# Mixture-of-experts layer inside a fused transformer kernel: the routing weights are multiplied into the hidden units by GpSimd, and the down projections add up in PSUM

## The chip, the cores and the metric

The kernel runs on one core of one Trainium2 chip. The metric is the device time of one execution in microseconds (us), and the median over several executions is compared. Each core has a matrix engine (TensorE, PE in the profile), a vector engine (VectorE, DVE), an activation engine (ScalarE, ACT), a general engine (GpSimd, POOL) and a queue engine (SyncE, SP) which here only issues DMAs. All of them run their own instruction streams in order and wait for each other by semaphores.

## The reference

Two transformer layers are applied to x of shape (32, 256, 128), 32 sequences of 256 tokens. The part that the change touches is the feed-forward block of the first layer, a dense mixture of 8 experts. With `x` the normalised input of the block, shape (B, T, D) = (32, 256, 128):

```python
weights = _routing_weights(x, Wr, temperature)        # (B, T, 8), per token
gate = jnp.einsum('btd,edi->beti', x, Wg)             # 8 experts, 128 inner units each
up = jnp.einsum('btd,edi->beti', x, Wu)
h = jax.nn.silu(gate) * up
e_out = jnp.einsum('beti,eid->betd', h, Wd)
out = jnp.einsum('bte,betd->btd', weights, e_out)     # weighted sum over the experts
```

The whole is `x += attention0; x += experts; x += attention1; x += fp4_ffn`, each on a layer-normalised x. The two attentions have 16 heads of 8 features each. The last block quantises activations and weights to a 4-bit grid in blocks of 16.

## The kernel before

Everything for one sequence (256 tokens, two tiles of 128, index `t`) is a pipeline of stages, and a body of the loop works on several sequences at once. In body `i` the stages are named by their sequences: `nx = i+1` (query and key projection of attention 0, row maxima), `a0 = i` (attention 0, routing), `f0 = i-1` (experts), `a1 = i-2` (attention 1), `t1 = i-3` (end of attention 1, gate and up of the last block), `f1 = i-4` (end of the last block). The body runs for i from -2 to 35. The programs of the five engines are written out by hand: each engine has its own `body(i)`, and the order of the calls in it is the order of its instructions.

A body of TensorE has two halves. In the first, for p = 0 to 9, stand `scores0(a0, p)` (head pair p of attention 0, p < 8), then `ups(f0, p)` for p < 4 and `downs(f0, p - 4)` for p = 4 to 7, then `values(a0, ...)` at odd p from 3 on, with pieces of the other stages between. In the second half stand the `max_scores(nx, h)` of 16 heads (the row maxima of the next sequence), mixed with `scores1(a1, p)`, `values(a1, ...)` and the projections, then `gates(a0, ...)`.

Attention operands reach their layout (8 features of 16 heads stacked on 48 partitions, in bfloat16 parts) by DMA within SBUF. SyncE does this in `stack(a, n)` at L313: 12 DMAs of 64 KB each (L321, L322), and one more of 24 KB for a0 (L325). `stack("a1", a1)` waits for `parts_ready`, which VectorE's `split` (L926 to L938) sets. `stack("a0", nx)` follows it in the queue and waits also until the last `scores0(a0, 7)` of the body is done (L317). `max_scores(nx, 0)` waits until all 13 have landed (L403).

The experts: `ups` writes the up projections to the PSUM pair SC[0], `hidden(n, u)` on VectorE multiplies two experts' units by the silu of the gates into `hg` (L1072), which is feature by token, `[128, 8, 256]`. `downs(n, u)` multiplies hg of token tile t by Wd, one PSUM result of 128x128 for each of four experts (L524), and `combine(n, u)` on VectorE adds them up: eight fused multiply-adds per token tile, each result times its token's routing weight (L1088). The routing weights `wts` are token by expert, `[128, 2, 8]`, made by `route_weights` at the very end of the body before (L1065).

GpSimd masks the exponentials of attention 0 in the first half (`mask_exp`, L1246), does `keep_x2` (L1272) at p = 4 and `apply_norm(3)` (L1225 to L1232) at p = 5, and squares the probabilities of attention 1 in the second half (L1262).

Of the kernel before, what the change touches and what calls it, by code (L numbers as in the profile page):

```python
# [72 lines left out]
def build(nc, B, x, wq0, wk0, wv0, bq0, bk0, bv0, wo0, bo0, wg, wu, wd, wr, temp,  # L73
          wq1, wk1, wv1, wo1, slopes, power, fg, fu, fd, out):
    ctx = ExitStack()
    with ctx:
# [91 lines left out]
        wts = sb("wts", [P, TT, E])  # L168
        experts_work = work[:, len(pair) * PAIR_COLS:].rearrange("p (s c) -> p s c", s=2)
# [62 lines left out]
        s_comb = sem("f0_unit_added")  # L232
# [51 lines left out]
        def _(sp):  # L284
# [46 lines left out]

            def store(n):
                sp.wait_ge(f1_y, count(n))
                settle(sp)
                sp.dma_start(out[n].rearrange("(t p) d -> p t d", p=P), y[:]).then_inc(stored, 16)

            def body(i):
                nx, a0, f0, a1, t1, f1 = i + 1, i, i - 1, i - 2, i - 3, i - 4
                if active(a1):
                    stack("a1", a1)  # L340
                if active(nx):
                    stack("a0", nx)
                if active(i + 2) and not (isinstance(i, int) and i + 2 == 0):
                    load_x(i + 2)
                if active(nx):
                    stack_max(nx)
                if active(f1):
                    store(f1)
# [5 lines left out]
        def _(pe):  # L354
# [84 lines left out]
            def scores1(n, p):  # L439
                if p == 0:  # L440
                    pe.wait_ge(at["a1", "rows_landed"], 16 * count(n, 12))
                    pe.wait_ge(at["a0", "p_exp"], count(n + 2, PAIRS))
                elif p == 1:
                    pe.wait_ge(x_ready[2], count(n + 1, 2))
                else:
                    pe.wait_ge(s_g, count(n, PAIRS, p - 1))
                scores("a1", n, p, (p + 1) % 2)
# [68 lines left out]
            def downs(n, u):  # L516

                t, half = u // 2, u % 2
                if u < 2:
                    pe.wait_ge(s_h, count(n, 4, 3 + u))  # L520
                else:
                    pe.wait_ge(s_comb, count(n, 4, u - 1))
                for e in range(4 * half, 4 * half + 4):
                    last = mm(SC[0][:, half, (e % 4) * D:(e % 4 + 1) * D], hg[:, e, t * P:(t + 1) * P], Wd[:, e, :],  # L524
                              start=True, stop=True)
                last.then_inc(s_down, 1)
# [277 lines left out]
        def _(dve):  # L804
# [106 lines left out]
            def norm(i, n):  # L911

                if i == 0:
                    dve.wait_ge(x_loaded, 16 * count(n))
                else:
                    dve.wait_ge(x_ready[i], count(n, 2 if i == 2 else 1))
# [86 lines left out]
            def residual(a, n):  # L1003
                dve.wait_ge(at[a, "projected"], count(n))
                src = MB[:, 0:TT * D].rearrange("p (t d) -> p t d", d=D)
                if a == "a0":
                    dve.wait_ge(xb_ready, count(n))

                    dve.wait_ge(x_ready[2], count(n - 1, 2))
# [5 lines left out]
            F0 = 16 + 8  # L1015
# [15 lines left out]
            def route_weights(n, st):  # L1031
# [33 lines left out]
                st.mark(V_.tensor_tensor(wts[:], wexp[:], wsum[:, :, None].to_broadcast([P, TT, E]), ALU.mult))  # L1065
# [8 lines left out]
            acc_step = sem("f0_acc_step")  # L1074
            acc = sb("f0_acc", [P, TT, D])

            def combine(n, u, between):

                t, half = u // 2, u % 2
                dve.wait_ge(s_down, count(n, 4, u + 1))  # L1080
                if u == 0:
                    dve.wait_ge(f0_step, count(n, F0))
                for e in range(4 * half, 4 * half + 4):
                    if e > 0:
                        dve.wait_ge(acc_step, count(n, TT * (E - 1), t * (E - 1) + e))
                    if e == E - 1:
                        dve.wait_ge(x2_copied, count(n - 1))
                    ins = V_.scalar_tensor_tensor(X[2][:, t, :] if e == E - 1 else acc[:, t, :], SC[0][:, half, (e % 4) * D:(e % 4 + 1) * D],  # L1088
                                                  wts[:, t, e:e + 1], X[1][:, t, :] if e == 0 else acc[:, t, :], ALU.mult,
                                                  ALU.add)  # L1090
                    if e < E - 1:
                        ins.then_inc(acc_step, 1)
                    else:
                        ins.then_inc(x_ready[2], 1)
                    next(between, None)

                if half == 0:
                    dve.wait_ge(acc_step, count(n, TT * (E - 1), t * (E - 1) + 4))
                else:
                    dve.wait_ge(x_ready[2], count(n, 2, t + 1))  # L1100
                dve.sem_inc(s_comb, 1)  # L1101
# [24 lines left out]
            def body(i):  # L1126
# [27 lines left out]
                if active(f0):  # L1154
                    combine(f0, 0, none)
                if active(t1):
                    residual("a1", t1)
                    norm(3, t1)
                if active(f0):
                    combine(f0, 1, quant_h)  # L1160
                run(quant_h)
                if active(f0):
                    for u in (2, 3):
                        combine(f0, u, quant_x)
                run(quant_x)
# [33 lines left out]
        def _(pool):  # L1199
# [66 lines left out]

            def keep_x2(n):
                pool.wait_ge(x_ready[2], count(n, 2))
# [17 lines left out]
            def body(i, square):  # L1286
                nx, a0, f0, a1, t1, f1 = i + 1, i, i - 1, i - 2, i - 3, i - 4
                for p in range(PAIRS):
                    if active(a0):
                        mask_exp(a0, p)  # L1290
                    if active(a1) and p == 4:
# [61 lines left out]
```

## Time and profile before

| | |
|---|---|
| time of three executions | 2453.46, 2460.47, 2462.17 us |
| median | 2460.47 us |
| the profiled execution's own time | 2456.04 us |
| its span, first to last instruction | 2454.3 us |
| busy share of the span | PE 68%, DVE 68%, ACT 54%, POOL 48% |
| mean granted TensorE clock | 0.805 |
| DMA | 63.86 MB, 127651 packets, mean 26 GB/s |

No engine is busy all the time, so what counts is which wait ends last in each body. The stretch from 1025 to 1096 us of the profile is one body in the middle of the run and is read below. In the program's names in the profile `work` is the buffer that holds hg, the silu of the gates and the probabilities; `sc`, `max_scores`, `mm_b` and `ot` are the PSUM tiles.

### The profile page before, as it was taken

The numbers are of one execution on the slowest core, as the hardware profiler recorded it, in microseconds if no ns is written. First come the engines' busy times: TensorE is split into PE (matmuls) and PEld (weight loads), VectorE is DVE, ScalarE is ACT, GpSimd is POOL, SyncE is SP. The second block draws the span as 40 slices with busy tenths as digits, with TensorE's granted clock in tenths as the row PEclk, the third lists the DMA queues.
The fourth block names the chain that finished last, engine by engine and source line by source line (L and its number), as shares of the span: only waits on it lengthen the run. The fifth ranks groups of instructions, "written<-read, shape, count | busy, mean of one in ns | idle before, by whom it ended". The sixth has DMA issues, their size and how long they took to land.

```text
span 2454.3 us, 42151 instructions
## 1 busy us (share of the span) xinstructions
PE 1670.1 (68%) x12299; PEld 1136.8 (46%) x12299; DVE 1678.3 (68%) x4439; ACT 1315.4 (54%) x2090; POOL 1167.0 (48%) x1424
## 2 busy tenths in 40 slices
PE   0677767777677677766766776676677666667654
PEld 0344445454444445444444554444455444444422
DVE  5356677776676777667677766767776776677633
ACT  0125555656555565655555555555555555556553
POOL 2124445555554455455445555544555554445442
PEclk9777788887787888788888877778887888889765
DMA  3112222211222221122222112222211222221110
GB/s 63 19 17 29 30 30 31 28 21 21 25 28 31 30 27 21 21 25 28 31 31 29 22 21 23 28 31 31 29 22 21 23 30 28 31 29 16 16 16 7
DMA packets 127651, 63.86 MB, mean 26 GB/s; under 512 B 8556, under 2 KB 127116, under 8 KB 127500
## 3 DMA queue, kind: packets, MB, share of 16 engines
q1 hardware_dynamic: 127598, 63.24, 23.2%
q8 instruction: 24, 0.39, 0.1%
q14 instruction: 29, 0.23, 0.0%
HBM read 6.97 MB, written 4.19 MB: 5 GB/s over the span
## 4 chain that ended last, share of the span: by engine, by line
PE 38%; DVE 15%; DMA 14%; SPq 12%; issue 10%; ACT 9%; POOL 0%; DVEq 0%; ACTq 0%; POOLq 0%
DMA QS_a<-QS_a 13%; SPq L322 6%; SPq L321 5%; PE mm_b L534 5%; PE ot L462 5%; PE sc L427 4%; PE sc L503 4%; PE sc L524 4%; PE max_scores L408 3%; DVE work L982 2%; PE max_scores L411 2%; DVE mparts L969 2%; DVE mx L957 2%; PE mm_b L552 2%; PE sc L428 2%
## 5 line engine op out<-in xcount | busy, mean ns | idle before, releaser
L1246 POOL TENSOR_SCALAR_AFFINE_SELECT work<-work 128x512 f32<-128x512 f32 x512 | 351.6, 689 | 964.7 <-ACT work L689 493.7
L957 DVE TENSOR_REDUCE mx<-max_scores 128x3 f32<-128x384 f32 x512 | 276.6, 551 | 371.2 <-PE max_scores L411 370.9
L1262 POOL TENSOR_TENSOR work<-work 128x768 f32<-128x768 f32 x256 | 376.3, 1470 | 21.3
L408 PE MATMUL max_scores<-causal,identb 128*128 128x256 bf16 x512 | 173.8, 339 | 266.1 <-DMA QS_a<-QS_a 242.2
L427 PE MATMUL sc<-QS_a,KS_a 96*128 96x256 bf16 x1024 | 265.3, 312 | 105.8 <-DMA KS_a<-qkp_a 50.2
L689 ACT ACTIVATE work<-sc 128x768 f32<-128x768 f32 x256 | 209.6, 819 | 207.9 <-PE sc L428 207.9
L982 DVE SCALAR_TENSOR_TENSOR work<-sc,work 128x768 f32<-128x768 f32 x256 | 243.7, 952 | 83.7 <-ACT work L704 68.8
L696 ACT ACTIVATE work<-sc,mhalf 128x768 f32<-128x768 f32 x256 | 230.4, 900 | 66.0 <-PE sc L428 66.0
L462 PE MATMUL ot<-work,V_a 128*32 128x256 f32 (+1 forms) x4096 | 247.7, 365 | 10.1 <-POOL work L1246 5.4
L428 PE MATMUL sc<-QS_a,KS_a 96*128 96x128 bf16 x1024 | 228.8, 243 | 0.0
L704 ACT ACTIVATE work<-work 128x768 f32<-128x768 f32 x256 | 215.7, 843 | 8.2
L702 ACT ACTIVATE work<-work 128x768 f32<-128x768 f32 x256 | 216.8, 847 | 4.2
L408 PEld LDWEIGHTS max_scores<-causal,identb 128*128 128x128 bf16 x512 | 60.8, 119 | 330.5 <-issue 227.5
L427 PEld LDWEIGHTS sc<-QS_a,KS_a 96*128 96x128 bf16 x1024 | 109.9, 107 | 217.0 <-DVE work L982 76.9
L661 ACT COPY xT<-mm_b 128x256 f32<-128x256 f32 x96 | 35.7, 372 | 289.9 <-PE mm_b L377 289.5
L524 PE MATMUL sc<-Wd,work 128*128 128x128 f32 x1024 | 145.0, 285 | 46.7 <-DVEq L1101 46.7
L411 PE MATMUL max_scores<-KS_a,QS_a 96*128 96x256 bf16 x512 | 173.0, 338 | 0.0
L503 PE MATMUL sc<-xT,Wg 128*128 128x256 f32 x512 | 171.6, 494 | 0.0
L462 PEld LDWEIGHTS ot<-work,V_a 128*32 128x32 f32 x4096 | 115.1, 118 | 119.9 <-issue 49.3
L513 PE MATMUL sc<-xT,Wu 128*128 128x256 f32 x512 | 143.3, 403 | 33.7 <-DVE work L1072 24.9
L534 PE MATMUL mm_b<-WguT,xT 128*128 128x352 f32 x256 | 143.9, 654 | 12.8 <-ACT fur L732 7.8
L524 PEld LDWEIGHTS sc<-Wd,work 128*128 128x128 f32 x1024 | 125.9, 194 | 54.5 <-DVEq L1101 53.4
(178 smaller groups left out, 3708.3 us busy)
## 6 DMA issues: line engine op xcount, KB each, us to landing
QS_a<-qkp_a SPq DMA_DIRECT2D x384, 64.0 KB
KS_a<-qkp_a SPq DMA_DIRECT2D x384, 64.0 KB
x_in<-in_x SPq DMA_DIRECT2D x32, 128.0 KB, 2.1
out<-y SPq DMA_DIRECT2D x32, 128.0 KB, 1.8
QS_a<-QS_a SPq DMA_DIRECT2D x32, 24.0 KB
QS_a<-mT SPq DMA_DIRECT2D x32, 24.0 KB
Wg<-in_wg SPq DMA_DIRECT2D x1, 512.0 KB
Wu<-in_wu SPq DMA_DIRECT2D x1, 512.0 KB
```

Source lines behind the costliest of these rows:

```text
L408: mm(diag, identb[:], causal[:, None, :].to_broadcast([P, 2, P]), start=True, stop=False, skip_group_check=True)
L427: mm(o[:, 0:T], k[:, h, 0:P], q[:, h, :], start=True, stop=True)
L428: last = mm(o[:, T:BLK], k[:, h, P:T], q[:, h, 0:P], start=True, stop=True)
L462: last = mm(o[:, 0:cols], V[a][:, t, h, :], src, start=g % 2 == 0 and t == 0, stop=g % 2 == 1 and t == 1, tile_position=(0, c), skip_group ...
L503: last = mm(o, Wg[:, e, :], xT[1][:], start=True, stop=True)
L524: last = mm(SC[0][:, half, (e % 4) * D:(e % 4 + 1) * D], hg[:, e, t * P:(t + 1) * P], Wd[:, e, :], start=True, stop=True)
L534: mm(MB[:, 0:FH], xT[3][:, t * P:(t + 1) * P], WguT[:, g, :], start=True, stop=True).then_inc(f1_up, 1)
L696: A(r, SC[(p + 1) % 2][:, :, 0:BLK], ACT.Abs, bias=mhalf[:, 0:1]).then_inc(s_abs, 1)
L957: V_.tensor_reduce(mx3[:, h, :], MX[:, h % 2, 0:BLK].rearrange("p (b k) -> p b k", k=P), AX.X, ALU.max).then_inc(s_max_read, 1)
L982: V_.scalar_tensor_tensor(PT["a1"][p % RING1][:], SC[(p + 1) % 2][:, :, 0:BLK], 0.5, rcp[p % RRING][:], ALU.max, ALU.mult).then_inc(s_g, 1)
L1246: return G.affine_select(out=z, in_=z, compare_op=ALU.is_ge, fill=fill, base=0, pattern=[[0, 2], [0, 2], [1, P]], channel_multiplier=-1)
L1262: ins = G.tensor_tensor(z[:], z[:], z[:], ALU.mult)
```

## The change

The multiplication by the routing weights moves ahead of the down projection. SyncE writes wts (8 KB) to a buffer in DRAM, waits until it is there, and reads it back to all 128 partitions, 8 KB each, into the new tile `wts_all` (`spread_weights`). GpSimd's `weigh(n, u)` multiplies each pair of experts in hg, in place, by the weights of its tokens; it stands after `mask_exp` at p = 2 to 5. `downs(n, u)` takes two experts and both token tiles, and adds all eight experts up in one PSUM result per tile. `combine(n)` is one addition of the residual, and it stands after the quantisation of the last block, where `combine`'s multiply-adds had been spread between the quantisation's steps.

```diff
+        wts_all = sb("wts_all", [P, T, E])
+        wts_dram = nc.dram_tensor("wts_dram", [T, E], FP32).ap()
...
+            def spread_weights(n):
+                sp.wait_ge(s_wts, count(n))
+                settle(sp)
+                sp.wait_ge(s_weighed, count(n - 1, 4))
+                settle(sp)
+                sp.dma_start(wts_dram.rearrange("(t p) e -> p t e", p=P), wts[:]).then_inc(wts_kept, 16)
+                sp.wait_ge(wts_kept, 16 * count(n))
+                settle(sp)
+                sp.dma_start(wts_all[:].rearrange("p t e -> p (t e)"),
+                             wts_dram.rearrange("t e -> (t e)").partition_broadcast(P)).then_inc(wts_landed, 16)
...
                 if active(nx):
                     stack_max(nx)
+                if active(a0):
+                    spread_weights(a0)
                 if active(f1):
                     store(f1)
...
                 elif p == 1:
-                    pe.wait_ge(x_ready[2], count(n + 1, 2))
+                    pe.wait_ge(x_ready[2], count(n + 1))
...
             def downs(n, u):
-                t, half = u // 2, u % 2
-                if u < 2:
-                    pe.wait_ge(s_h, count(n, 4, 3 + u))
-                else:
-                    pe.wait_ge(s_comb, count(n, 4, u - 1))
-                for e in range(4 * half, 4 * half + 4):
-                    last = mm(SC[0][:, half, (e % 4) * D:(e % 4 + 1) * D], hg[:, e, t * P:(t + 1) * P], Wd[:, e, :],
-                              start=True, stop=True)
+                if u == 0:
+                    pe.wait_ge(s_h, count(n, 4))
+                pe.wait_ge(s_weighed, count(n, 4, u + 1))
+                for e in (2 * u, 2 * u + 1):
+                    for t in range(TT):
+                        last = mm(SC[0][:, t, 0:D], hg[:, e, t * P:(t + 1) * P], Wd[:, e, :], start=e == 0, stop=e == E - 1)
                 last.then_inc(s_down, 1)
...
-                st.mark(V_.tensor_tensor(wts[:], wexp[:], wsum[:, :, None].to_broadcast([P, TT, E]), ALU.mult))
+                dve.wait_ge(wts_kept, 16 * count(n - 1))
+                V_.tensor_tensor(wts[:], wexp[:], wsum[:, :, None].to_broadcast([P, TT, E]), ALU.mult).then_inc(s_wts, 1)
...
-            def combine(n, u, between):
... (16 multiply-adds per sequence, with their waits)
+            def combine(n):
+                dve.wait_ge(s_down, count(n, 4))
+                dve.wait_ge(x2_copied, count(n - 1))
+                V_.tensor_tensor(X[2][:], SC[0][:, :, 0:D], X[1][:], ALU.add).then_inc(x_ready[2], 1)
...
-                if active(f0):
-                    combine(f0, 0, none)
                 if active(t1):
                     residual("a1", t1)
                     norm(3, t1)
+                run(quant_h)
+                run(quant_x)
                 if active(f0):
-                    combine(f0, 1, quant_h)
-                run(quant_h)
-                if active(f0):
-                    for u in (2, 3):
-                        combine(f0, u, quant_x)
-                run(quant_x)
+                    combine(f0)
...
+            def weigh(n, u):
+                pool.wait_ge(wts_landed, 16 * count(n))
+                pool.wait_ge(s_h, count(n, 4, u + 1))
+                settle(pool)
+                z = hg[:, 2 * u:2 * u + 2, :]
+                G.tensor_tensor(z, z, wts_all[:, :, 2 * u:2 * u + 2].rearrange("p t e -> p e t"),
+                                ALU.mult).then_inc(s_weighed, 1)
...
                         mask_exp(a0, p)
+                    if active(f0) and 2 <= p < 6:
+                        weigh(f0, p - 2)
```

The remaining edits turn the waits on two `x_ready[2]` counts per sequence into waits on one.

## Rows read from the trace of the kernel before

**Rows 1.** The page's first line.
```profile
span 2454.3 us, 42151 instructions
```

**Rows 2.** The waits: engine and line, whom it waited for, us in total, times, longest.
```profile
PE max_scores L408 <- DMA QS_a<-QS_a: 242.2, 31, 9.9
...
SPq L273 <- PE sc L428: 78.5, 31, 6.1
```

**Rows 3.** Timeline of SyncE's queue: start, us of the issue, line, transfer.
```profile
1024.89 0.75 SPq L330 DMA_DIRECT2D QS_a<-mT  x1
...
1036.75 0.69 SPq L321 DMA_DIRECT2D QS_a<-qkp_a  x1
...
1047.38 0.62 SPq L321 DMA_DIRECT2D QS_a<-qkp_a  x1
...
1055.70 1.08 SPq L325 DMA_DIRECT2D QS_a<-QS_a  x1
...
1095.87 0.75 SPq L330 DMA_DIRECT2D QS_a<-mT  x1
```

**Rows 4.** Two stretches: busy us by engine, granted clock, DMA share, GB/s.
```profile
1028.00:1037.50 9.50, 8.52 (x67) 6.30 (x66) 6.66 (x12) 8.33 (x16) 1.94 (x3) 1.00 0.00 0
1037.50:1064.50 27.00, 15.23 (x148) 10.63 (x146) 19.46 (x62) 12.82 (x17) 11.94 (x17) 0.83 0.62 59
```

**Rows 5.** Timeline of TensorE, with the idle time before an instruction.
```profile
1047.07 0.22 PE L428 MATMUL sc<-QS_a,KS_a 96*128 96x128 bf16 x1
1048.82 1.16 PE L524 MATMUL sc<-Wd,work 128*128 128x128 f32 x8 [1.53 <-DVEq L1101]
...
1066.79 0.39 PE L408 MATMUL max_scores<-causal,identb 128*128 128x256 bf16 x1 [7.82 <-DMA QS_a<-QS_a]
```

**Rows 6.** Groups of instructions, shapes kept apart: busy us, mean ns, idle before.
```profile
L1088 DVE SCALAR_TENSOR_TENSOR f_acc<-sc,wts,f_acc 128x128 f32<-128x128 f32 x384 | 130.6, 340 | 9.3 <-DVE f_acc L1088 0.9
...
L1284 POOL TENSOR_TENSOR hq<-fgr,fur 128x704 f32<-128x704 f32 x32 | 53.4, 1668 | 51.7 <-ACT fgr L792 51.5
...
L1240 POOL TENSOR_TENSOR xb<-x_in,bo 128x256 f32<-128x256 f32 x32 | 23.3, 727 | 0.0
...
L1010 DVE TENSOR_TENSOR x_a<-mm_b,xb 128x256 f32<-128x256 f32 x32 | 13.6, 424 | 21.8 <-PE mm_b L489 21.7
```

**Rows 7.** Timeline of GpSimd in the first half of the body.
```profile
1033.91 1.26 POOL L1246 TENSOR_SCALAR_AFFINE_SELECT work<-work 128x512 f32<-128x512 f32 x1 [1.52 <-ACT work L689]
1037.47 0.88 POOL L1246 TENSOR_SCALAR_AFFINE_SELECT work<-work 128x512 f32<-128x512 f32 x1 [2.29 <-ACT work L689]
1038.81 0.64 POOL L1246 TENSOR_SCALAR_AFFINE_SELECT work<-work 128x512 f32<-128x512 f32 x1 [0.46 <-ACT work L689]
...
1049.65 1.24 POOL L1246 TENSOR_SCALAR_AFFINE_SELECT work<-work 128x512 f32<-128x512 f32 x2
```

**Rows 8.** Timeline of VectorE: the routing weights, and the last `hidden`.
```profile
1027.50 0.17 DVE L1065 TENSOR_TENSOR wts<-wexp,wsum 128x16 f32<-128x16 f32 x1
...
1041.10 0.68 DVE L1072 TENSOR_TENSOR work<-sc,work 128x512 f32<-128x512 f32 x1
```

**Rows 9.** Timeline of SyncE at the start: a load broadcast to all partitions.
```profile
4.34 0.43 SPq L295 DMA_DIRECT2D bv<-in_bv  x1
```

**Rows 10.** Stretches with loads from DRAM, columns as in the stretches above.
```profile
1002.00:1002.50 0.50, 0.50 (x4) 0.50 (x3) 0.03 (x1) 0.49 (x1) 0.50 (x1) 0.50 0.71 210
...
6.00:8.50 2.50, 0.00 (x0) 0.00 (x0) 1.90 (x34) 0.00 (x0) 2.50 (x1) 1.00 0.74 48
10.50:11.00 0.50, 0.00 (x0) 0.00 (x0) 0.00 (x0) 0.00 (x0) 0.50 (x1) 1.00 1.02 418
```

**Rows 11.** DMA issues: transfer, count, KB each, median us to landing.
```profile
x_in<-in_x SPq DMA_DIRECT2D x32, 128.0 KB, 2.1
```

**Rows 12.** The chain that ended last, in order of time, near the end.
```profile
2298.49 0.17 DVE wts L1065
...
2303.90 0.62 SPq L321
```

More of the change, by code:

```diff
@@ L231, in build @@
         s_down = sem("f0_down_made")
-        s_comb = sem("f0_unit_added")
+        s_wts = sem("f0_weights_ready")
+        wts_kept = sem("f0_weights_kept")
+        wts_landed = sem("f0_weights_landed")
+        s_weighed = sem("f0_hidden_weighed")
         f0_step = sem("f0_dve_step")
@@ L915, in norm @@
                 else:
-                    dve.wait_ge(x_ready[i], count(n, 2 if i == 2 else 1))
+                    dve.wait_ge(x_ready[i], count(n))
                 st = Steps(dve, ln_step[i], 2, n)
@@ L1007, in residual @@
                     dve.wait_ge(xb_ready, count(n))
-                    dve.wait_ge(x_ready[2], count(n - 1, 2))
+                    dve.wait_ge(x_ready[2], count(n - 1))
                     V_.tensor_tensor(X[1][:], src, xb[:], ALU.add).then_inc(x_ready[1], 1)
@@ L1013, in residual @@
                     V_.tensor_tensor(X[3][:], src, x2_kept[:], ALU.add).then_inc(x_ready[3], 1)
-            F0 = 16 + 8
+            F0 = 16 + 7
             def route_dist(n):
@@ L1072, in hidden @@
                 V_.tensor_tensor(view(hg), SC[0][:, u % 2], view(sg), ALU.mult).then_inc(s_h, 1)
-            acc_step = sem("f0_acc_step")
-            acc = sb("f0_acc", [P, TT, D])
-            def combine(n, u, between):
[L1079 to L1101, printed above, removed]
+            def combine(n):
+                dve.wait_ge(s_down, count(n, 4))
+                dve.wait_ge(x2_copied, count(n - 1))
+                V_.tensor_tensor(X[2][:], SC[0][:, :, 0:D], X[1][:], ALU.add).then_inc(x_ready[2], 1)
             FX, FQ = 9, 9
@@ L1265, in prob_pair @@
                 ins.then_inc(at["a1", "p_ready"], 1)
+            def weigh(n, u):
[5 more added lines that the diff above has]
+                                ALU.mult).then_inc(s_weighed, 1)
             def keep_x2(n):
-                pool.wait_ge(x_ready[2], count(n, 2))
+                pool.wait_ge(x_ready[2], count(n))
                 pool.wait_ge(x_ready[3], count(n - 1))
```

## The prediction

> **What bounds the kernel now.** I read the page first. It shows a span of 2454.3 us [rows 1] with no engine busy all the time, so the answer must lie in waits. The waits, sorted by their total, give for TensorE one large item: the first `max_scores` of a body waits for the DMA that completes the stacked queries and keys of attention 0, 242.2 us in 31 waits [rows 2]. The timelines of one body show it in place. The body begins at 1024.89 us and the next one at 1095.87, a period of 71.0 us [rows 3]. TensorE's last `scores0` starts at 1047.07, and `max_scores` starts at 1066.79 after 7.82 us of idleness [rows 5].
>
> Next I asked whether this DMA is late because it is issued late or because it is slow. SyncE issues the 12 transfers for attention 1 from 1036.75 on and the 13 for attention 0 from 1047.38 to 1055.70, one in about 0.69 us [rows 3]. Between 1037.5 and 1064.5 the DMA engines move 59 GB/s at a share of 0.62, and between 1028 and 1037.5 they move nothing [rows 4]. 24 transfers of 64 KB and one of 24 KB are 1.60 MB, and 1.60 MB at 59 GB/s is 27 us: this stretch holds these transfers and nothing else, and it goes on for 9 us after the last issue. So the transfers form one unbroken queue, which drains more slowly than SyncE fills it. It starts at about 1038 with the first stack of a1, drains one transfer in 1.1 us, and ends where `max_scores` starts. The reader is to see that two things move its end one for one: the start of the first stack, and any other work put into the queue.
>
> How late may the second stack be issued without a gap in the queue? The 12 of a1 occupy it until 1038 + 12 x 1.11 = 1051.3. A transfer shows up about 1.2 us after its issue starts (1036.75 against 1038), so the first of a0 may be issued until 1050.1. It is issued at 1047.38 now. The slack is 2.7 us. Up to the queue's end other work has room as well. What TensorE, ScalarE and GpSimd do between `scores0(7)` and 1066.8 has about 7 us of slack.
>
> **Part 1: VectorE's additions go.** 16 multiply-adds of 0.34 us [rows 6] are 5.5 us per body, and one addition of 128x256 comes in, taken at 0.42 us like the residual additions of that size [rows 6]. In VectorE's order they stand behind the last `hidden`, which ends at 1041.78 [rows 8], when the DMA queue is already running. The fourth `downs` no longer waits 1.53 us for them [rows 5], but it stands behind `scores0(7)`, so the stacks do not start sooner. What is behind it reaches the same DMA wait. Gain 0. If that cover were gone (a body without `nx`, of which there are few), up to 1.5 to 5 us per body would be seen.
>
> **Part 2: the matmuls.** Both kernels make 16 products of 128x128x128 per sequence. Nothing is added or removed: 0.
>
> **Part 3: GpSimd's four multiplications, 128x512 each.** The two nearest rows with two separate inputs are 1668 ns for 704 columns and 727 ns for 256 [rows 6]. The line through them gives 1.27 us for 512. The inner step of wts_all is 8 elements, which none of those rows has. GpSimd's masks also take 0.64, 0.88 or 1.26 us for one and the same shape [rows 7], so others can hold it up. I take w = 1.9 us, with bounds of 1.27 and 2.5 us (the latter is the line's value times the 1.26/0.64 of the masks).
>
> The Trainium skill, GPSIMD Engine Reference, section "Performance pitfalls for Q7 kernels", says that reads with a step of more than 8 bytes cost half as much again. By it w would be 1.9 us, and the sum stays as it is; the trace has no such read to compare.
>
> Now the queueing. The first `weigh` can start after the third mask, at 1038.35 [rows 7], if the weights are there. Between the multiplications stand masks of 0.73 us with their gaps. TensorE's `downs(2)` needs the third multiplication, at 1038.35 + 3w + 1.46, then takes 1.1 us, and `scores0(7)` ends 0.55 us later: 41.5 + 3w, which is 1047.2 for w = 1.9. Before, it was 1047.3. `downs(0)` must also wait for the last `hidden`, 1041.78 [rows 8], some 0.4 us more than now, since it needed only three of the four. The slack of 2.7 us covers this up to w = 2.85 us. The fourth multiplication stands ahead of `apply_norm(3)`, on which the quantisation of x on VectorE waits, then `combine`, then `scores1(1)`. GpSimd's last mask of this half moves from 1050.9 [rows 7] to about 1053.9. I estimate, from 3 us more on GpSimd, that `combine` ends near 1056.5 and the last ScalarE work of this stretch near 1064. That is still ahead of 1066.8. Cost 0.
>
> **Part 4: SyncE and the two new DMAs.** The weights are ready at 1027.67 [rows 8]. SyncE is past its issues then. First DMA: issue 0.7, landing 2.1 us like x_in's [rows 11], so 1030.5. SyncE stands still until then. Behind it is only the store of y, which nobody needs before the next body, and the stacks come at 1036.75. Second DMA: issue until about 1031.1, data from about 1031.9. It moves 128 rows of 8 KB, 1.05 MB, two thirds of what the stacks move. Its data must be through by 1038 at the latest, when the stack's first would start. So it may take D = 6.0 us, or 175 GB/s. Every us above goes into the queue and moves its end: cost D - 6.0 per body. The landing at 1031.9 + D is in time for the first `weigh` under the same condition.
>
> What is D? Weight loads with long rows run at 418 GB/s [rows 10]: D = 2.5 us. x_in runs at 210 GB/s [rows 10]: 5.0 us. But the stretch in which the two small broadcast loads lie, issued from 4.34 us on [rows 9], ran at 48 GB/s with a share of 0.74 [rows 10]: D = 22 us. The new DMA is like the weight loads in its length of row and like the second in that all rows are read from one place. The first loads of the program mix there, so the slowness needn't be the broadcast's. I take 250 GB/s, D = 4.2 us, cost 0, nearer to the rows with long contiguous pieces; the other end, 16 us per body, stays for the range.
>
> The Trainium skill, DMA: Bandwidth & Descriptors, section "Bandwidth", gives 6.15 us for 1 MB (issued from GpSimd). With that D the cost would be an estimated 0.15 us per body, some 5 us in all; no row here has a transfer of that size.
>
> **Part 5: the end.** In the body after the last sequence has entered, the weights are ready at 2298.66 and the stack is issued at 2303.90 [rows 12], only 5.2 us later instead of 9.1. The broadcast's data (2302.9 to 2307.1) would lie in the stack's way for about 2 us, once.
>
> **Sum.** 30 bodies x 0 + 2 us = 2 us on the profiled execution's 2456.04 us (span 2454.3, 1.7 us around it). This execution is 0.2% below the median of 2460.47, so I forecast 2462 us against the median.
>
> **Rivals.** (a) The broadcast is slow. For it: the 48 GB/s stretch, and 128 reads of the same 8 KB. Against it: 418 GB/s for long rows. It decides from D = 6.4 us (0.4 us x 30 = 12 us). At 105 GB/s, between the ends, D = 10 and the cost is 4.0 x 30 = 120 us: 2580 us. At 48 GB/s it is 16 x 30 = 480 us: 2940 us. (b) GpSimd is the new bound: w above 2.85 us, by the step or by contention with VectorE. At w = 3.5 the stack starts 3 x 0.65 = 1.95 us too late, 59 us in all: 2519 us. Against it: w would have to be twice the line through the rows. (c) Faster: if the DMA wait isn't as complete a cover as I read it, what `downs` waited for VectorE is gained, 1.53 us x 30 = 46 us: 2415 us. Against it: in [rows 5] the wait comes after `scores0(7)`, and 7.82 us of idleness follow.
>
> **Chances and range.** Forecast (no change) 0.57, (a) 0.33, (b) 0.04, (c) 0.06. A difference of 0.5%, 12 us, is about what can be told from none. Own range of the forecast: 2450 to 2473 us. The range that holds 8 in 10 leaves out the lower part of (c) and the half of (a) with D above 10 us: 2447 to 2580 us. Faster 0.06, same 0.57, slower 0.37.
>
> **What the profile after would show.** Step 1: no multiply-adds at VectorE's old line, and `max_scores` still waiting for the DMA of QS_a for 6 to 10 us per body. Step 3: GpSimd's new multiplication at 1.3 to 2.5 us, and the first issue of the a0 stack 10.0 to 13.3 us behind the first of a1 (now 10.6). Step 4: a burst of DMA in the 6 us before the stacks at 175 GB/s or more. The prediction is wrong if that burst runs into the stacks, if TensorE's `downs` or GpSimd's `weigh` wait long for `wts_landed`, or if the period isn't 71 us to within 0.4.

## The result and the profile after

The changed kernel takes 2466.38 us (median of 8 runs, 2464.60 to 2472.33), the kernel before on the same chips 2456.40 us (8 runs, 2453.46 to 2462.17). The ratio is 1.004, with a 95% interval of 1.0029 to 1.0051: 10 us, or 0.4%, slower. That is within the 0.5% called "no change" in the prediction, but the interval shows a real loss. The profiled execution took 2465.14 us.

The first lines of the page of the kernel after, and its lines for the new multiplication and the new transfer (KB each, median us to landing); the first answers to [rows 1]:

```profile
span 2463.4 us, 41720 instructions
...
PE 1722.4 (70%) x12299; PEld 1159.0 (47%) x12299; DVE 1671.3 (68%) x3959; ACT 1317.0 (53%) x2090; POOL 1384.7 (56%) x1552
...
L1262 POOL TENSOR_TENSOR work<-work,wts_all 128x512 f32<-128x512 f32 x128 | 219.2, 1712 | 8.6 <-DMA wts_all<-wts_dram 8.3
...
wts_all<-wts_dram SPq DMA_DIRECT2D x32, 1024.0 KB, 5.0
```

GpSimd has gained 218 us of work (it had 1167.0 us), as much as its 128 multiplications take. VectorE has lost 480 instructions, but only 7 us of busy time (it had 1678.3 us). We come back to that.

The waits of the kernel after, which answer to [rows 2]:

```profile
PE max_scores L427 <- DMA QS_a<-QS_a: 166.1, 31, 9.5
...
PE sc L542 <- DVE work L1090: 39.4, 29, 1.4
PE sc L542 <- POOL work L1262: 36.6, 35, 1.7
...
POOL work L1262 <- DMA wts_all<-wts_dram: 8.3, 1, 8.3
```

The wait for the stacked queries and keys is still there in every body. It is shorter (242.2 us before). The `downs` wait for GpSimd and VectorE, 76.0 us together, where they waited 46.7 us for the unit additions before:

```profile
PE sc L524 <- DVEq L1101: 46.7, 30, 3.3
```

GpSimd waits for the broadcast once in the whole run.

SyncE's queue over the same body, the counterpart of [rows 3]:

```profile
1023.74 0.76 SPq L336 DMA_DIRECT2D QS_a<-mT  x1
...
1028.55 0.33 SPq L346 DMA_DIRECT2D wts_all<-wts_dram  x1
...
1035.75 0.70 SPq L327 DMA_DIRECT2D QS_a<-qkp_a  x1
...
1047.81 0.61 SPq L327 DMA_DIRECT2D QS_a<-qkp_a  x1
...
1055.63 0.73 SPq L331 DMA_DIRECT2D QS_a<-QS_a  x1
```

The broadcast is issued 7.2 us ahead of the first stack. The second stack begins 12.06 us behind the first, against 10.63 us before. Three stretches of this body follow (busy time by engine, granted clock, DMA share, GB/s): from the broadcast to the stacks, the stacks, and half a microsecond inside the broadcast. The first two answer to [rows 4]:

```profile
1029.50:1036.00 6.50, 6.35 (x52) 4.91 (x52) 4.21 (x8) 5.62 (x14) 1.90 (x2) 1.00 0.59 182
1036.50:1064.50 28.00, 16.77 (x148) 11.15 (x146) 19.76 (x47) 12.83 (x17) 18.62 (x21) 0.81 0.60 57
1031.50:1032.00 0.50, 0.50 (x4) 0.17 (x2) 0.00 (x0) 0.50 (x3) 0.00 (x0) 1.00 1.09 442
```

The broadcast is over by about 1033.5, some 4 us after it began and 3 us before the stacks need the engines. They then drain at 57 GB/s (59 before). TensorE's timeline, the counterpart of [rows 5], with the idle time before an instruction:

```profile
1042.12 1.16 PE L542 MATMUL sc<-Wd,work 128*128 128x128 f32 x8 [1.42 <-DVE work L1090]
...
1048.80 1.16 PE L542 MATMUL sc<-Wd,work 128*128 128x128 f32 x8 [1.09 <-POOL work L1262]
...
1065.95 0.39 PE L427 MATMUL max_scores<-causal,identb 128*128 128x256 bf16 x1 [5.46 <-DMA QS_a<-QS_a]
```

`max_scores` starts 30.2 us behind the first stack's issue, against 30.0 us before: the queue covers all that became later ahead of it. Over 25 bodies the mean period is 71.3 us in both profiles. (The body that the front part shows, 71.0 us, is a short one with a granted clock of 0.83; the usual has 0.81 and takes 71.6 to 71.7 us in both kernels, the shown one of after with 71.70 among them.)

So most of the 9.1 us of extra span is elsewhere in these two profiles. From the last `stack_max` to the end, before took 220.4 us and after 227.4. The last `stack_max`, the last weights and the first stack behind them, on SyncE and VectorE after ([rows 12] has two of them before: weights 2298.49, stack 2303.90):

```profile
2235.96 0.72 SPq L336 DMA_DIRECT2D QS_a<-mT  x1
...
2311.63 0.64 SPq L327 DMA_DIRECT2D QS_a<-qkp_a  x1
```

```profile
2305.18 0.17 DVE L1083 TENSOR_TENSOR wts<-wexp,wsum 128x16 f32<-128x16 f32 x1
```

Before, `stack_max` was issued at 2233.92, the weights came 64.6 us later and the stack 5.4 us after them. Now it is 69.2 and 6.5 us. So 4.7 us are lost in a single body: the one in which no next sequence's stack runs. The broadcast, issued at 2307.16, has moved its data by about 2312, and the stack's data begins behind that.

The same stretch, from the last `stack_max` to the last weights, in the kernel before, in the kernel after and in run 5 below, which has no multiplications:

```profile
2233.92:2298.49 64.57, 48.38 (x344) 31.95 (x343) 42.38 (x118) 41.03 (x63) 33.55 (x39) 0.85 0.13 17
2235.96:2305.18 69.22, 53.03 (x335) 35.42 (x334) 40.85 (x102) 40.30 (x61) 40.55 (x43) 0.74 0.16 30
```

```profile
2229.58:2295.10 65.52, 51.77 (x343) 34.25 (x343) 38.75 (x103) 41.13 (x63) 34.18 (x39) 0.77 0.14 17
```

Without the multiplications 1.0 of the 4.7 us is left, so 3.7 go with them. The granted clock differs as well (0.85, 0.74, 0.77), and no run separates the two. Nor does one profile of each kernel place the whole loss. The last `stack_max` comes at 2233.9 us before and at 2229.6 in run 5, both without multiplications, and at 2236.0 after and 2239.0 in run 6, both with them: some of the 10 us may lie in the bodies ahead of it, which these profiles can't settle.

**What VectorE pays.** The 512 additions that went took 175.2 us when their times are added up, and the new ones take 13.4 us, 162 us less. Neighbouring instructions overlap a little, though, and busy time counts that once. The kernel of run 5 below has only the new additions and no multiplications on GpSimd, and there VectorE is busy for 1555.4 us, 123 us less than before. In the changed kernel it became 7 us less busy. The groups of instructions show why; before:

```profile
L937 DVE TENSOR_TENSOR qkp_a<-qkr_a,qkp_a 128x512 bf16<-128x512 f32 x64 | 44.8, 700 | 1.2
L931 DVE TENSOR_TENSOR qkr_a<-qk_a,qkp_a 128x512 f32<-128x512 f32 x64 | 43.9, 686 | 90.7 <-ACT qkp_a L679 65.7 <-ACT qkp_a L677 25.1
```

and after:

```profile
L948 DVE TENSOR_TENSOR qkr_a<-qk_a,qkp_a 128x512 f32<-128x512 f32 x64 | 79.5, 1242 | 89.9 <-ACT qkp_a L696 64.8 <-ACT qkp_a L694 25.0
L954 DVE TENSOR_TENSOR qkp_a<-qkr_a,qkp_a 128x512 bf16<-128x512 f32 x64 | 78.1, 1220 | 1.2
```

These two and `hq<-qv,qsc` (28.5 to 62.1 us in total) cost 102.5 us more, the cast between them 10 us and one more product of the quantisation 7 us: 120 us. The busy time of this kernel is 116 us above that of run 5. The timelines of VectorE and GpSimd in the shown body have the cause side by side:

```profile
1038.50 0.49 DVE L1015 TENSOR_TENSOR on_a<-ot,rden_a 128x128 f32<-128x128 f32 x2
1038.91 0.68 DVE L1090 TENSOR_TENSOR work<-sc,work 128x512 f32<-128x512 f32 x1
1039.51 1.96 DVE L948 TENSOR_TENSOR qkr_a<-qk_a,qkp_a 128x512 f32<-128x512 f32 x1
1041.39 0.68 DVE L1090 TENSOR_TENSOR work<-sc,work 128x512 f32<-128x512 f32 x1
...
1042.75 1.89 DVE L954 TENSOR_TENSOR qkp_a<-qkr_a,qkp_a 128x512 bf16<-128x512 f32 x1
...
1047.41 2.09 DVE L857 TENSOR_TENSOR hq<-qv,qsc 128x704 f32<-128x704 f32 x1
```

```profile
1037.33 1.51 POOL L1262 TENSOR_TENSOR work<-work,wts_all 128x512 f32<-128x512 f32 x1
...
1039.40 1.51 POOL L1262 TENSOR_TENSOR work<-work,wts_all 128x512 f32<-128x512 f32 x1
...
1042.41 1.69 POOL L1262 TENSOR_TENSOR work<-work,wts_all 128x512 f32<-128x512 f32 x1
...
1046.60 2.15 POOL L1262 TENSOR_TENSOR work<-work,wts_all 128x512 f32<-128x512 f32 x1
```

The VectorE operations with two inputs in SBUF that fall on a multiplication of GpSimd wait for it or are stretched by it: 0.68 us become 1.96, 0.69 become 1.89, 0.89 become 2.09. Operations that read one input from PSUM keep their times: in the whole profile 59 of the 128 `on_a` products lie to a third or more under a multiplication, and they take 0.29 us like the others, and so do 7 of the `hidden` (L1090), with 0.69 against 0.68 us. The first subtraction of the a0 split (L948) stands ahead of the last `hidden`. Its 1.28 us are most of the 1.44 us by which `hidden` ends later in its body than before, and the first `downs` waits 1.42 us for it. The Trainium skill, GPSIMD Engine Reference, section "Key points", says that GpSimd shares its SBUF interfaces with VectorE, with contention for VectorE instructions that have two SBUF inputs; these rows agree.

### The profile page after: what moved, and what is told of

It reads as the page before. It is cut to its first block, busy times and chain, and to the rows that moved or that the text cites. A ratio compares the mean times of both kernels' runs of the same rounds, so it can differ in the third digit from the quotient of the medians.

```text
span 2463.4 us, 41720 instructions
## 1 busy us (share of the span) xinstructions
PE 1722.4 (70%) x12299; PEld 1159.0 (47%) x12299; DVE 1671.3 (68%) x3959; ACT 1317.0 (53%) x2090; POOL 1384.7 (56%) x1552
## 4 chain that ended last, share of the span: by engine, by line
PE 36%; DVE 18%; DMA 13%; issue 11%; SPq 10%; ACT 9%; POOL 1%; DVEq 1%; ACTq 0%; POOLq 0%
DMA QS_a<-QS_a 12%; PE mm_b L551 5%; SPq L328 5%; SPq L327 5%; PE sc L522 4%; PE ot L481 4%; PE sc L542 4%; PE sc L446 4%; PE max_scores L427 3%; DVE qkr_a L948 2%; DVE work L999 2%; DVE mx L974 2%; PE mm_b L569 2%; DVE mparts L986 2%; PE max_scores L430 2%
## 5 line engine op out<-in xcount | busy, mean ns | idle before, releaser
L446 PE MATMUL sc<-QS_a,KS_a 96*128 96x256 bf16 x1024 | 282.3, 328 | 74.5 <-DVE work L999 25.7
L481 PE MATMUL ot<-work,V_a 128*32 128x256 f32 (+1 forms) x4096 | 252.0, 370 | 82.9 <-POOL work L1236 78.4
L447 PE MATMUL sc<-QS_a,KS_a 96*128 96x128 bf16 x1024 | 244.3, 255 | 0.0
L1262 POOL TENSOR_TENSOR work<-work,wts_all 128x512 f32<-128x512 f32 x128 | 219.2, 1712 | 8.6 <-DMA wts_all<-wts_dram 8.3
L542 PE MATMUL sc<-Wd,work 128*128 128x128 f32 x1024 | 150.7, 292 | 76.0 <-DVE work L1090 39.4
```

The costliest lines, as they stand in the source:

```text
L446: mm(o[:, 0:T], k[:, h, 0:P], q[:, h, :], start=True, stop=True)
L447: last = mm(o[:, T:BLK], k[:, h, P:T], q[:, h, 0:P], start=True, stop=True)
L481: last = mm(o[:, 0:cols], V[a][:, t, h, :], src, start=g % 2 == 0 and t == 0, stop=g % 2 == 1 and t == 1, tile_position=(0, c), skip_group ...
L542: last = mm(SC[0][:, t, 0:D], hg[:, e, t * P:(t + 1) * P], Wd[:, e, :], start=e == 0, stop=e == E - 1)
```

## The experiments

Twelve kernels were run. The kernel before had medians of 2455.4 to 2457.6 us beside them, and ratios are against it.

**1 and 2. Is the DMA queue the bound?** VectorE's split for a1 runs ahead of the quantisation steps instead of between them, in the kernel before and in the one after:

```
+                run(split1)
                 for _ in range(4):
-                    next(split1, None)
                     next(quant_h, None)
-                run(split1)
```

> The kernel before the change, with one reordering on VectorE: the three steps of attention 1's split run back to back instead of alternating with steps of the 4-bit quantisation, so the first stack of transfers is issued about 1.3 us earlier in each body. Theory (the period is set by one unbroken queue of transfers that begins with this stack): the queue's end moves by the same 1.3 us, 30 bodies, about 40 us less than before: 2417 us. Rival (the wait on the transfers is only where other lateness collects, and the queue is not the bound): under 10 us of gain, 2447 or more.

> The same reordering in the changed kernel. The second stack was issued 12.1 us behind the first one in the changed kernel (10.6 before) and would now be 13.4 us behind, just at the 13.3 us up to which I found slack. Theory: 1.2 to 1.3 us less in each of 30 bodies, 36 to 40 us under the changed kernel's 2466, so about 2428. Rival (the GpSimd multiplications have used up the slack, so an earlier first stack gains nothing): 2455 to 2466.

Measured: 2402.08 us (ratio 0.9775, 0.975 to 0.980) and 2418.66 us (0.9841, 0.981 to 0.9873). The first gains 2.0 us per body. SyncE's queue in one body of the first:

```profile
1003.27 0.75 SPq L330 DMA_DIRECT2D QS_a<-mT  x1
...
1013.12 0.69 SPq L321 DMA_DIRECT2D QS_a<-qkp_a  x1
...
1072.68 0.75 SPq L330 DMA_DIRECT2D QS_a<-mT  x1
```

The first stack follows the body's start by 9.85 us (11.86 before), and the next body follows the first stack by 59.56 us (59.12 before). The period moves with the stack's start nearly one for one, as the prediction says of the bound. That the gain is 2.0 and not 1.3 us comes at least in part from the split itself: without the quantisation between its steps its cast takes 0.43 us instead of 0.86. With the stacks 2 us earlier the changed kernel is 17 us slower than its counterpart, not 10. In the mean of the last 25 full bodies its second stack is issued 14.3 us behind the first, past the 13.3 us up to which the prediction saw slack, and `max_scores` starts 30.8 us behind the first stack; in run 1 it is 12.6 and 30.1 us.

**3. Does the broadcast's length cost anything?** Two more copies of it, issued ahead:

```
+                for k in range(2):
+                    sp.dma_start(wts_copy[k][:], wts_dram...partition_broadcast(P)).then_inc(copy_landed[k], 16)
                 sp.dma_start(wts_all[:]...)
```

> The changed kernel, with two more broadcast reads of the weights (1 MB each, into tiles that nobody reads) ahead of the one that is used. One read's data took about 3.5 us in the changed kernel's profile (1029.6 to 1033.5), and the stack's first data came at 1037.1. Three reads would end near 1040, some 2.7 us into the stack. Theory: cost 2.7 us x 30 = 80 us over the changed kernel, 2547 us (2505 to 2570). Rival (transfers in flight overlap with the stack, which fills only part of the DMA engines): under 20 us, 2486 at most. Rival (each extra MB costs its full 3.3 us even where the queue was empty): 200 us, 2666.

Measured: 2472.79 us (1.0072, 1.0047 to 1.0096), 6 us over the changed kernel. Both expectations were far too high, for one reason: a read takes less than either assumed. Three 1-us stretches of a body:

```profile
1049.00:1050.00 1.00, 1.00 (x10) 0.91 (x9) 1.00 (x3) 1.00 (x4) 0.09 (x1) 1.00 1.01 418
...
1053.00:1054.00 1.00, 0.60 (x4) 0.20 (x2) 0.95 (x4) 0.00 (x0) 0.19 (x1) 1.00 0.80 186
1054.00:1055.00 1.00, 1.00 (x18) 0.56 (x18) 1.00 (x2) 0.00 (x0) 1.00 (x1) 1.00 0.65 52
```

The three reads run from 1044.5 to 1053.2, 2.9 us each, at 377 GB/s in the mean (with the store of y among them). The stack is issued at 1050.66 and its data would start 1.2 us later, so the reads overrun it by only 1.2 us. Worked out one for one that is 36 us, and 6 us are seen. The profile has even these elsewhere: the first six bodies end 14 us later than in the changed kernel, and the 25 behind them take 71.0 us in the mean against 71.3. Why is open.

**4. GpSimd's load doubled:** each multiplication is preceded by one of the same inputs into a spare tile.

```
+                G.tensor_tensor(idle[:], z, wts_all[...], ALU.mult).then_inc(idle_made, 1)
                 G.tensor_tensor(z, z, wts_all[...], ALU.mult)
```

> The changed kernel, with each GpSimd multiplication done twice (the first into a tile that nobody reads): w goes from 1.7 to about 3.4 us. Theory (slack of 2.7 us ahead of the second stack, of which 1.4 are used): the last scores0 comes 3 x 1.7 = 5.1 us later, less what GpSimd's idle time of 0.9 us before the mask takes up, so 2.9 us too late for the queue; 30 bodies, about 87 us: 2553 us (2505 to 2600). Rival (GpSimd is already the bound, every us counts): 4 x 1.7 x 30 = 204 us: 2670. Rival (no bound there at all): 2466 to 2480.

Measured: 2497.56 us (1.0168, 1.0145 to 1.0190), 31 us over the changed kernel. The new load is felt at `downs`:

```profile
L544 PE MATMUL sc<-Wd,work 128*128 128x128 f32 x1024 | 184.5, 335 | 205.2 <-POOL work L1267 183.0 <-DVE work L1092 22.2
```

In the mean of 25 bodies the second stack is issued 14.5 us behind the first, 2.3 us later than in the changed kernel, where my 3w gave 5.1. `max_scores` comes 30.7 us behind the first stack instead of 30.1. So with twice the load the slack of 13.3 us is used up, and the queue ends 0.6 us later. Little of the loss comes from that: these 25 bodies take 71.7 us in the mean against 71.3. Of the 32 us between the two profiles, 16 are lost in the first six bodies, 9 in these 25 and 7 behind the last `stack_max`.

**5 and 6. Which part of the change costs the 10 us?** One kernel keeps the regrouped products and drops multiplication, broadcast and their waits (its output lacks the routing weights). The other keeps the multiplications, by a constant 0.125 in place of the weights, and drops the DMAs:

```
-                if active(a0):
-                    spread_weights(a0)
...
-                    if active(f0) and 2 <= p < 6:
-                        weigh(f0, p - 2)
```

```
-                if active(a0):
-                    spread_weights(a0)
...
+                G.memset(wts_all[:], 0.125), ...
```

> The changed kernel without the weighting: neither the two DMAs of the weights nor GpSimd's four multiplications (the output lacks the routing weights). What is left of the change is the accumulation in PSUM and VectorE's single addition in place of 16 multiply-adds. Theory (VectorE's work lies under the transfers in all bodies but the last ones): no gain in the steady bodies, at most some us in the last ones: 2448 to 2457 against 2456 for the kernel before. Rival (VectorE's relief is worth something and the multiplications on GpSimd took it back): 2410 to 2440.

> The changed kernel with the multiplications on GpSimd but without the two DMAs: the tile of the weights is set to 0.125 once at the start. Theory (the whole loss lies in the last bodies, where GpSimd's fourth multiplication delays the normalisation and holds up VectorE): the same as the changed kernel, 2462 to 2467. Rival (the loss comes from the broadcast): as before, 2456 or less.

Measured: 2456.62 us (1.0000, 0.9988 to 1.0013) and 2468.62 us (1.0041, 1.0027 to 1.0055). So VectorE's relief and the regrouped products together give nothing, the two DMAs cost nothing, and the whole loss is the multiplications. The slower VectorE operations go the same way, the one kernel first:

```profile
L951 DVE TENSOR_TENSOR qkp_a<-qkr_a,qkp_a 128x512 bf16<-128x512 f32 x64 | 44.8, 701 | 1.2
```

```profile
L952 DVE TENSOR_TENSOR qkp_a<-qkr_a,qkp_a 128x512 bf16<-128x512 f32 x64 | 78.1, 1221 | 1.2
```

Without the multiplications VectorE is busy for 1555.4 us, with them and without the broadcast for 1671.4. The busy times of run 5:

```profile
PE 1687.7 (69%) x12299; PEld 1144.1 (47%) x12299; DVE 1555.4 (63%) x3959; ACT 1313.9 (54%) x2090; POOL 1183.9 (48%) x1424
```

**7 and 8. With the cover taken away:** both kernels with 6 transfers per stack instead of 12 (three of the six products of high and low parts are left out of the scores).

```
-                for t, (i, j) in enumerate(TERMS):
+                for t, (i, j) in enumerate(TERMS[:3]):
```

> The kernel before the change with the cover taken away: each stack copies 3 of the 6 pairs of terms, 6 transfers instead of 12 (the scores lose low-order terms), so the queue of transfers lasts about 14 us instead of 27. Theory: the period shrinks by 5 to 9 us until the next chain takes over, 30 bodies: 2190 to 2310 us.

> The changed kernel with the same short stacks. Here the stretch behind the experts is no longer covered by the transfers. Theory (the cover hid both VectorE's relief and GpSimd's new load): slower than the short-stack version of the kernel before by 1 to 3.5 us in each of 30 bodies, as in the last bodies of the full kernels, 30 to 105 us or 1.3 to 4.5%. Rival (VectorE's 5 us of relief come out once the cover is gone): faster than it by 1% or more.

Measured: 2183.69 us (0.8888, 0.8872 to 0.8904) and 2272.84 us (0.9244, 0.9226 to 0.9262). With half the queue the kernel before is 273 us faster, and `max_scores` hardly waits for it any more (6.4 us in all). The change then costs 89 us, 4.1%, or 3 us per body. TensorE's timeline in the second kernel and, below it, its largest wait on VectorE for GpSimd:

```profile
1034.07 0.86 PE L481 MATMUL ot<-work,V_a 128*32 128x256 f32 x16 [2.72 <-POOL work L1236]
```

```profile
DVE qmax L830 <- POOL xh L1222: 88.9, 32, 4.7
```

The fourth multiplication (2.15 us, together with `hq`) stands ahead of the normalisation that `qmax` waits for (2.75 us in this body) and of the two masks that the `ot` products wait for (2.72 us). In the kernel before with short stacks `qmax` waits 0.52 us in the body looked at. The same two waits are in the last body of the changed kernel, where no next sequence's transfers run; TensorE, then VectorE:

```profile
2268.26 0.86 PE L481 MATMUL ot<-work,V_a 128*32 128x256 f32 x16 [2.67 <-POOL work L1236]
```

```profile
2267.05 0.42 DVE L830 TENSOR_REDUCE qmax<-xh 128x16 f32<-128x256 f32 x1 [2.70 <-POOL xh L1222]
```

These two waits are not what the multiplication costs, however. In the last body of run 5, without multiplications, they are 2.54 and 2.42 us, and run 11 has them in its steady bodies.

**9. The broadcast put in the stack's way:** it waits until the first split is done.

```
+                sp.wait_ge(at["a1", "parts_ready"], count(n - 1))
+                settle(sp)
                 sp.dma_start(wts_all[:]...)
```

> The changed kernel, with the broadcast read of the weights held back until VectorE has the parts for attention 1's stack, so that it is issued directly ahead of the stack instead of 7 us earlier. The 1 MB took about 2.9 us in the run with three reads (8.5 us in all). Theory (work ahead of the stack in the queue moves its end one for one): 2.9 us in each of 30 bodies, 87 us over the changed kernel: 2553 us (2530 to 2570). Rival (the stack fills only 0.62 of the DMA engines, so most of the 1 MB fits beside it, as the three reads cost 6 us in all where 36 us were due): 2466 to 2490.

Measured: 2532.07 us (1.0331, 1.0296 to 1.0367), 66 us over the changed kernel, 2.2 us per body. The theory of one queue wanted 2.9, the rival none or little. The edit does more than the theory reckons with, though. The first stack is issued behind the broadcast and so comes later itself, and GpSimd gets the weights later; one body on SyncE, and GpSimd's first multiplication:

```profile
1200.44 0.33 SPq L348 DMA_DIRECT2D wts_all<-wts_dram  x1
...
1202.07 0.69 SPq L327 DMA_DIRECT2D QS_a<-qkp_a  x1
```

```profile
1205.74 1.60 POOL L1264 TENSOR_TENSOR work<-work,wts_all 128x512 f32<-128x512 f32 x1 [3.54 <-DVE work L1092]
```

In the mean of 25 bodies the first stack is issued 0.9 us later in its body, the second 14.3 us behind the first (12.2 in the changed kernel), and `max_scores` starts 31.4 us behind it (30.1). Run 4 had the second stack as late and `max_scores` at 30.7 us. So of the 1.3 us by which the queue lasts longer, some 0.6 may be the late second stack, and only the rest is the broadcast's data. That a broadcast in the stack's way costs time is shown, that it moves the queue's end one for one is not.

**10. The last body mended?** The fourth multiplication moves behind `apply_norm(3)`:

```
-                    if active(f0) and 2 <= p < 6:
+                    if active(f0) and 2 <= p < 5:
                         weigh(f0, p - 2)
...
+                    if active(f0) and p == 5:
+                        weigh(f0, 3)
```

> The changed kernel, with GpSimd's fourth multiplication moved behind the normalisation for the last block (apply_norm(3)), which it delayed by 2.2 us. Theory (in the last bodies this delay goes through VectorE's quantisation to the next scores, and in the others it is covered): 2 to 5 us less than the changed kernel, 2461 to 2464. Rival (the fourth down projection, now later, holds up the values and the combination by as much): 2466 or more.

Measured: 2470.15 us (1.0054, 1.0036 to 1.0071). No gain, as the rival said. TensorE no longer waits for the masks at `ot` (0.3 us in all instead of 78.4), but the `downs` wait 140.6 us for GpSimd instead of 36.6.

**11 and 12. The parts without cover:** runs 5 and 6 on top of the short stacks.

> The kernel without the weighting (no DMAs of the weights, no multiplications on GpSimd; the output lacks the routing weights), with the short stacks of 6 transfers. Compared with short_stacks_before, 2184 us, it shows what VectorE's relief is worth where the transfers cover nothing. Theory (the relief comes out once the cover is gone): 1 to 2 us in each of 30 bodies, 2125 to 2155. Rival (even then VectorE's additions lie beside other waits, as in the last bodies): 2175 to 2190.

> The same with GpSimd's multiplications by a constant tile put back, still without the two DMAs. Theory (all of the 89 us between the two short-stack kernels is GpSimd's load): 2265 to 2280. Rival (a good part is the 1 MB of transfer): 2230 or less.

Measured: 2188.86 us (0.8901, 0.8876 to 0.8926) and 2266.29 us (0.9233, 0.9204 to 0.9263). Without its weighting the change is within 5 us of the kernel before even here, where I expected 29 to 59 us of gain. With a constant weight it has 83 of the 89 us. Run 11 has the two waits that stood out in run 8, at nearly the same size (88.9 us for `qmax` and 78.4 us for `ot` there), and is 84 us faster:

```profile
DVE qmax L827 <- POOL xh L1218: 79.4, 32, 3.2
PE ot L479 <- POOL work L1232: 72.3, 30, 2.6
```

What differs is the way to `max_scores`. In the mean of 25 bodies the second stack is issued 10.8 us behind the first in run 11 and 12.1 us in run 8, and `max_scores` starts 21.6 and 24.5 us behind it: 2.9 us per body. Half of that is there when the second stack is issued, with the held-up VectorE ahead of the last `hidden`; which operations behind it cost the rest is open.

## Why the prediction was right, and where it missed

**The bound.** Right. `max_scores` waits for the queue in each body (5.46 us in the shown one), the end of the queue is 30.2 us behind its start as before, and runs 1 and 2 moved that end by moving its start. The 5.46 us lie under the 6 to 10 us that the prediction named, since TensorE is done with the work ahead of it later. The period is 71.3 us in the mean, inside the 71 us to within 0.4. The usual body of 71.6 to 71.7 us is outside, but it is so in the kernel before too: the 71.0 us came from a short body.

**Part 1, VectorE's relief worth 0.** Right as a result (run 5). Wrong was the aside that 1.5 to 5 us per body would be seen with the cover gone: run 11 saw none. The additions filled waits that VectorE has anyway, and the 1.53 us that `downs` waited turned into others: from the kernel before to run 5, VectorE's wait for GpSimd's normalised x goes from 21.1 to 79.4 us and TensorE's for the masks at `ot` from 5.4 to 72.3 us.

**Part 2.** No run shows a cost of regrouping the products: run 5 is equal to the kernel before.

**Part 3, the multiplication.** Size nearly right: w was 1.71 us in the mean (1.51 undisturbed, up to 2.15) against 1.9. The line through the rows gave 1.27, so the real value is 19% above it; the half more of the Trainium skill's GPSIMD Engine Reference, section "Performance pitfalls for Q7 kernels", was too much for this read. The queueing was mis-sized. I priced only GpSimd's own delay: the second stack 0.1 us earlier, `downs(0)` 0.4 us late. Measured were 1.4 us later for the stack, 1.42 us of wait for `downs(0)`. The term that I left out is what the multiplication does to VectorE at the same time. The bounds (10.0 to 13.3 us between the first issues of the two stacks) held it: 12.06. The estimate of 3 us more on GpSimd behind its fourth multiplication was about right (masks end at 1053.4, 29.7 us into the body against 26.0 in [rows 7]).

**Part 4, the broadcast.** Right, rival (a) is out. D was about 4 us in place (4.2 expected, 6.0 allowed), and 2.9 us per read when three run back to back. The Trainium skill, DMA: Bandwidth & Descriptors, section "Bandwidth", has 6.15 us for 1 MB issued from GpSimd; from SyncE here the data alone took about 4 us, and issue to landing 5.0 us.

**Part 5, the end.** This step failed. It expected 2 us once, from a broadcast that collides with the stack. There was no collision. The body took 4.7 us longer for another reason, and the whole end 7.0 us. Of the 4.7 us, 3.7 go with the multiplications: run 5, without them, takes 65.5 us to the last weights, and run 6, with them and without any broadcast, 69.2 us like the changed kernel. No stack runs there, so the load of the multiplications, which I called free in Part 3 because of the cover, is not free where that cover ends. The lower granted clock may have a part in this, and no run separates it. The other 2.4 us of the end are not laid to the multiplications by these profiles: behind the last weights run 5 takes 158.6 us and the changed kernel 158.2, against 155.8 before. I had looked at bodies without `nx` for what VectorE's relief would gain, not for what GpSimd's load would cost.

**The sum.** 2462 us were forecast against a median of before of 2460; by the 2456.4 us of all its runs the forecast would have been 2458, and 2466.4 was measured: 8 us short, of which the profiles have 5 in the end (7.0 us where 2 were forecast). That the total came out as "no change" is in part luck: it needed the multiplications' effect on VectorE, which no term held, to stay inside the slack of the second stack.

**Rivals (b) and (c).** (b) did not occur at w = 1.71. Runs 2 and 4 show its beginning, with the second stack 14.3 and 14.5 us behind the first and the queue's end 0.6 to 0.7 us later; a microsecond of w costs less than the 3 us assumed. (c) is out by runs 5 and 11.

**Open.** Which operation of the last bodies costs how much of the 7 us (run 10 moved one and gained nothing), and what the granted clock has to do with it; how much of the 10 us lies ahead of the end; why the overrun of run 3 cost so little, and why runs 3 and 4 lose most in the first six bodies; and where the rest of the gain in run 1 comes from.

## What to carry to other kernels

Work that lies under a transfer queue is worth nothing either way, until that queue ends or shrinks: price a change twice, once under the cover and once for the first and last bodies, and move the queue's start before anything else. That is the version that beats both kernels here: run 1, the kernel before with one loop reordered, at 2402.08 us, 2.2% faster. And moving arithmetic from VectorE to GpSimd doesn't just move it: count what VectorE's two-input operations lose while GpSimd runs, here 116 of the 123 us by which it would have been less busy.

## What the hardware showed that I had not expected

- VectorE and GpSimd hold each other up on SBUF: VectorE's 128x704 product goes from 0.89 to 2.09 us, its 128x512 subtraction from 0.68 to 1.96, GpSimd's 128x512 product from 1.51 to 2.15 us. VectorE operations with an input in PSUM stay as they were.
- 128 copies of one 8 KB row out of DRAM run as fast as loads of distinct long rows: 442 GB/s at the peak of the broadcast, 418 for weights [rows 10], and about 270 GB/s over the 3.9 us of its data. So reading one place 128 times is not slow in itself; what slowed the stretch at 6 to 8.5 us no run shows.
